# An attention and expert kernel: TensorE's wait for each scores step placed ahead of the last matmul of the attend step before it

## The diff under test

The waits of scores n for n from 3 to 15 move into attend n - 3, ahead of its very last matmul, which is the third one of the product into A3. The product of that step is written out as its three matmuls. Scores 2 keeps its wait where it was. Attend n keeps its own wait on `kn_ready` only in steps 14 and 15.

```diff
--- before.py
+++ after.py
@@ -1915,6 +1915,14 @@
                     uv(c, W[(3 + 2 * i) % 4] if i < TT - 1 else A[3], slice(e * P, (e + 1) * P),
                        slice((i // KE) * HALF, (i // KE + 1) * HALF))
 
+            def scores_ready(b, n):
+
+                pe.wait_ge(kn_ready, 16 * b + n - 1)
+                if n == TH:
+                    pe.wait_ge(k_ready, 2 * b + 2)
+                if n == TT:
+                    pe.wait_ge(q_ready, 2 * b + 2)
+
             def scores(b, n):
 
                 h, j = n // TT, n % TT
@@ -1926,19 +1934,16 @@
                     pe.wait_ge(v_biased, 5)
                 elif n == 1:
                     pe.wait_ge(u_ready, TT * b + 6)
-                else:
-                    pe.wait_ge(kn_ready, 16 * b + n - 1)
-                if n == TH:
-                    pe.wait_ge(k_ready, 2 * b + 2)
-                if n == TT:
-                    pe.wait_ge(q_ready, 2 * b + 2)
+                elif n == 2:
+                    scores_ready(b, n)
                 ks, qs = slice(j * P, (j + 1) * P), slice(h * HALF, (h + 1) * HALF)
                 product(nc, W[n % 2][:, :], k_hi[:, ks], k_lo[:, ks], q_hi[:, qs], q_lo[:, qs], True, True
                         ).then_inc(qk_done, 1)
 
             def attend(b, n):
                 h, j = n // TT, n % TT
-                pe.wait_ge(kn_ready, 16 * b + n + 1)
+                if n + 2 >= 16:
+                    pe.wait_ge(kn_ready, 16 * b + n + 1)
                 if h == 0:
                     pe.wait_ge(v_ready, TT * b + j + 1)
                 for e in range(KE):
@@ -1952,8 +1957,12 @@
                         pe.wait_ge(v_biased, TT * (b + 1))
                         pe.wait_ge(u_ready, TT * (b + 1))
                     es = slice(e * P, (e + 1) * P)
-                    last = product(nc, A[e][:, :], v_hi[:, j, es], v_lo[:, j, es], kn_hi[:, n % KR, :],
-                                   kn_lo[:, n % KR, :], j == 0, j == TT - 1)
+                    nc.tensor.matmul(A[e][:, :], v_lo[:, j, es], kn_hi[:, n % KR, :], start=j == 0, stop=False)
+                    nc.tensor.matmul(A[e][:, :], v_hi[:, j, es], kn_lo[:, n % KR, :], start=False, stop=False)
+                    if e == KE - 1 and n + 3 < 16:
+                        scores_ready(b, n + 3)
+                    last = nc.tensor.matmul(A[e][:, :], v_hi[:, j, es], kn_hi[:, n % KR, :], start=False,
+                                            stop=j == TT - 1)
                     if j == TT - 1 and e < KE - 1:
                         last.then_inc(acc_done, 1)
                 last.then_inc(kv_done, 1)
```

## The computation

```python
uv = silu(xn @ uv_w.T + uv_b)
u, v, base = (uv[..., :E], uv[..., E:2 * E], uv[..., 2 * E:])
base = _rope(base[:, :, None, :] * gamma[None, None] + beta)
q, k = (base[:, :, 0, :], base[:, :, 1, :])
qk = jnp.einsum('bis,bjs->bij', q, k)
kernel = jnp.square(relu(qk / SQRT_S + bias[None]))
out = u * jnp.einsum('bij,bje->bie', kernel, v)
return out @ o_w.T + o_b + shortcut
```

## The kernel as it stood

| | before |
|---|---|
| median of 3 runs | 614.36 us |
| the profiled execution, its own time | 614.61 us |
| span of its trace | 612.7 us |
| TensorE (PE) busy | 598.7 us, 98% |
| weight loads (PEld) busy | 499.9 us, 82% |
| VectorE (DVE) busy | 511.3 us, 83% |
| ScalarE (ACT) busy | 388.5 us, 63% |
| GpSimd (POOL) busy | 298.4 us, 49% |
| granted TensorE clock, mean | 0.997 |

### Its profile

The page is one execution under the profiler, slowest core; times in us unless marked ns, Lnnn a source line. Parts: engine busy times, 40 slices in busy tenths (PEclk is TensorE's granted clock), DMA queues, the critical chain, the costliest instruction groups (busy, mean ns, idle before and its releaser), DMA issues.

```text
span 612.7 us, 9586 instructions
## 1 busy us (share of the span) xinstructions
PE 598.7 (98%) x2912; PEld 499.9 (82%) x2912; DVE 511.3 (83%) x925; ACT 388.5 (63%) x669; POOL 298.4 (49%) x354
## 2 busy tenths in 40 slices
PE   8999999999999999999999999999999999999995
PEld 7778788878888878888878888878888888888884
DVE  6888987888977878977978868899898989887864
ACT  4783545683546582556584424769797978878653
POOL 4871624874204874204874020776464646443431
PEclk9999999999999999999999999999999999999998
DMA  8202322002322012422015205265856557475303
GB/s 272 62 1 70 104 68 70 0 30 74 104 69 69 2 35 68 110 61 68 0 35 172 54 0 172 71 199 163 219 174 155 175 151 227 134 214 157 128 0 103
DMA packets 73858, 61.90 MB, mean 101 GB/s; under 512 B 28896, under 2 KB 69600, under 8 KB 73824
## 3 DMA queue, kind: packets, MB, share of 16 engines
q1 hardware_dynamic: 73120, 60.55, 33.8%
q10 hardware_dynamic: 704, 0.93, 0.5%
HBM read 46.39 MB, written 15.09 MB: 100 GB/s over the span
## 4 chain that ended last, share of the span: by engine, by line
PE 82%; DVE 8%; POOL 3%; issue 3%; ACT 3%; DMA 1%; DVEq 0%; SPq 0%; ACTq 0%; POOLq 0%
PE A L61 14%; PE A L62 14%; PE A L63 14%; PE W L61 9%; PE W L63 8%; PE W L62 8%; PE A L2023 3%; PE A L2024 3%; PE A L2028 3%; PE W L2063 1%; PE W L2060 1%; PE W L2059 1%; PE A L2033 1%; PE A L2037 1%; PE A L2034 1%
## 5 line engine op out<-in xcount | busy, mean ns | idle before, releaser
L923 ACT ACTIVATE kn_hi<-W 128x512 fp32r<-128x512 f32 x64 | 38.1, 596 | 106.2 <-DVE W L1420 106.1
L61 PE MATMUL A<-kn_hi,v_lo 128*128 128x512 f32 x256 | 99.8, 390 | 1.1 <-DVE o L1336 1.1
L63 PE MATMUL A<-kn_hi,v_hi 128*128 128x512 f32 x256 | 99.7, 389 | 0.0
L62 PE MATMUL A<-kn_lo,v_hi 128*128 128x512 f32 x256 | 99.7, 389 | 0.0
L776 POOL TENSOR_TENSOR w_lo<-w_raw,w_hi 128x512 fp32r<-128x512 f32 x32 | 46.2, 1444 | 53.9 <-ACT w_hi L1140 53.9
L1614 DVE TENSOR_TENSOR h_lo<-h,h_hi 128x512 fp32r<-128x512 f32 x64 | 53.5, 837 | 14.8 <-ACT h L1114 14.3
L1113 ACT ACTIVATE h_hi<-A,b1c 128x512 fp32r<-128x512 f32 x64 | 44.0, 687 | 28.8 <-PE A L63 24.9
L61 PEld LDWEIGHTS A<-kn_hi,v_lo 128*128 128x128 f32 x256 | 48.1, 188 | 11.8 <-issue 1.7
L63 PEld LDWEIGHTS A<-kn_hi,v_hi 128*128 128x128 f32 x256 | 48.1, 188 | 10.1
L62 PEld LDWEIGHTS A<-kn_lo,v_hi 128*128 128x128 f32 x256 | 48.0, 188 | 10.1
L1415 DVE SCALAR_TENSOR_TENSOR kt<-W,bias 128x512 f32<-128x512 f32 x64 | 43.8, 685 | 14.6 <-PE W L63 14.3
(11 more groups left out here) (254 smaller groups left out, 1750.4 us busy)
## 6 DMA issues: line engine op xcount, KB each, us to landing
w_raw<-in_w SPq DMA_DIRECT2D x16, 1024.0 KB, 6.6
xres<-in_x SPq DMA_DIRECT2D x8, 512.0 KB, 3.5
x_dram<-xres SPq DMA_DIRECT2D x8, 512.0 KB, 3.0
xf<-x_dram SPq DMA_DIRECT2D x16, 256.0 KB, 5.4
xr<-x_dram SPq DMA_DIRECT2D x16, 256.0 KB, 7.7
out<-xr SPq DMA_DIRECT2D x14, 256.0 KB, 3.4
xin<-in_x SPq DMA_DIRECT2D x3, 1024.0 KB, 5.3
hats_dram<-xhat SPq DMA_DIRECT2D x6, 512.0 KB, 3.0
```

Source lines behind the costliest of these rows:

```text
L61: nc.tensor.matmul(out, w_lo, x_hi, start=start, stop=False)
L62: nc.tensor.matmul(out, w_hi, x_lo, start=False, stop=False)
L63: return nc.tensor.matmul(out, w_hi, x_hi, start=False, stop=stop)
```

## Forecast, written ahead of the run

The prediction took TensorE to bound the kernel where the change acts. It summed 614.4 + 4.1 + 1.2 = 619.7 us, expected some given back in later waits, and forecast 619.2 us, range 616.6 to 620.8.

## Measured

The kernel now needs 0.82% more time.

The changed kernel takes 619.41 us (median of 6 runs, 619.16 to 619.71) against 614.44 us for the kernel before on the same chips (6 runs, 614.06 to 614.76). The ratio is 1.0082, with a 95% interval of 1.007 to 1.0094, so it is 5.0 us slower. The prediction was 619.2 us, in a range of 616.6 to 620.8.

A forecast was written before the change was run, and what follows sets the result against it.

The forecast's parts named there:

- TensorE sets the time there: Attention stages: TensorE is the bound, its matmuls following each other at 0.23 us and the engine busy 98% of the span.
- The large term: Step 12, wait now ahead of attend 9's last matmul and both projections: TensorE stalls in each batch, together 4.1 us.
- The small term: Eight moved waits for late tiles: the last attend matmul runs behind the wait, 0.23 us each, 1.8 us, about 1.2 remaining.
- two of the eight: Step 11 of batches 0 and 3: their 0.23 us delays only eat into the stall at step 12.
- met waits and the repeated wait cost nothing: Attend steps: a repeated wait already met cost nothing, so leaving it out should bring nothing.
- VectorE's own lateness in batch 0: Batch 0: likely swallows one of the small delays of 0.23 us each.
- about 0.5 us is given back in later waits: Later waits of TensorE: some of the loss returns, taking the forecast from 619.7 to 619.2 us.
- The strongest rival: Eight late waits hide the first score's weight load (0.9 us), step 12's stall is recovered: 613.5 us; chance of faster 0.03.

The follow-up runs named there:

- the two part kernels: The changed kernel with step 12's wait left in its old place, 616.38 us; the changed kernel with only step 12's wait moved and the repeated wait restored, 618.13 us.

## Review

### Why the prediction was right

The main cause of the measured 5.0 us is one of the thirteen moved waits. Step 12's wait stood behind two projections (48 matmuls, 5.7 us of work that does not need the tile). It now stands ahead of the last matmul of attend 9, and so ahead of both. VectorE finishes the tile that the wait asks for (kn of step 10) about 0.7 to 1.0 us after that matmul's turn, and TensorE stands still in every one of the four batches. With this wait alone moved the kernel took 618.13 us against 614.42; with all moved but this one it took 616.38 us.

Point by point:

- *That TensorE sets the time there, so an idle stretch on it goes straight into the end.* This held. The changed kernel has the same matmuls at the same clock, the stretch from the first scores to the expert stage grew by 5.4 us in the traces, and from a load early in the expert stage to the end it was 230.95 us before and 230.91 after.
- *The large term, 4.1 us, the stall at step 12.* This held. It was worked out per batch from the start of the last attend matmul, the end of VectorE's tile, 0.05 us of release and 0.11 us for a weight load no longer covered. It came to 1.17, 0.91, 0.91 and 1.15 us. The kernel with only this wait moved lost 1.14, 0.90, 0.88 and 1.17 us. In the changed kernel itself the tile of batch 0 ends at 75.86 and the load starts at 75.92, and the matmul behind the wait is recorded with 0.50 us instead of 0.39.
- *The small term, 0.23 us for each of eight tiles that had been late before.* This held. Before, the last attend matmul was in flight while TensorE waited; now it comes behind the wait. With everything moved but step 12 the kernel lost 2.0 us, 0.25 us for each of the eight.
- *That two of the eight (step 11 in batches 0 and 3) only eat into the stall at step 12.* This held: adding the losses of the two part kernels gives 0.32 us more than the changed kernel lost in batch 0, and 0.29 us more in batch 3, but only 0.05 and 0.03 us more in batches 1 and 2, where step 11 was not late.
- *That met waits and the repeated wait cost nothing.* This held. Moving only the waits of early tiles gave 614.52 us, and leaving out only the repeated wait gave 614.73 us, both without a measurable difference.
- *That VectorE's own lateness in batch 0 swallows one of the small delays, 0.2 us.* This missed. Behind the first half of batch 0, attend 8 waits until VectorE's gate (its product of the bank A0 with u) has read the bank. With everything moved but step 12, the first matmul of attend 8 started 34.08 us after the load of the first scores, against 33.85 before and 33.82 and 33.84 in the two kernels without a moved late wait: the delay of 0.23 us from step 3 came through whole. VectorE's lateness hid nothing, because VectorE itself had stood waiting for TensorE's scores until about 10 us ahead of the gate and then worked on without a gap. The last such wait, in the kernel before and in the one with everything moved but step 12:

```profile
57.81 0.69 DVE L1415 SCALAR_TENSOR_TENSOR kt<-W,bias 128x512 f32<-128x512 f32 x1 [0.30 <-PE W L63]
...
57.50 0.69 DVE L1415 SCALAR_TENSOR_TENSOR kt<-W,bias 128x512 f32<-128x512 f32 x1 [0.30 <-PE W L63]
```

Counted from the load of the first scores that is 22.60 and 22.91 us, so VectorE was itself moved back. TensorE's wait at the gate is recorded with 1.09 us before and 1.00 after, but 1.00 also stands in the kernel that only leaves out the repeated wait, so it is no sign of a delay taken up. Batch 0 lost 0.57 us, of which 0.10 arises without a moved late wait as well; the other 0.47 are two delays of 0.23.
- *That about 0.5 us is given back in later waits.* This missed too. In batches 1 to 3 TensorE's waits at steps 1 and 2 kept their length (0.50 to 0.52 and 0.44 us before and after). The tiles they wait for are made from TensorE's own earlier matmuls, so that they moved back with it is the likely reason. With only step 12's wait moved, the four batches kept 4.09 us of the 4.1.

The two misses are 0.7 us together, and both made the forecast too fast. Without them the sum of terms would have been 619.9 us, and the median is 619.41. That the total came out within 0.2 us, closer than its terms, is luck: in the profiled execution the two misses are made up for by the start, which reached the first scores 0.68 us earlier than in the kernel before. Most of such a difference seems to belong to the execution and not to the kernel: in all six kernels the order of the start times is nearly that in which the profiled execution lay below or above its own kernel's median. How much of the 0.45 us between the 5.42 us of the traces and the 4.97 us of the medians is chance stays open; the interval of the ratio reaches to 5.8 us.

The strongest rival was that the first scores' weight load gets hidden in the eight late waits, and that VectorE gets ahead during the stall at step 12, so that the stall is recovered. The second half did not happen: the 4.09 us stayed. In the first half it was overlooked that the last attend matmul now stands behind the wait as well. The load of the scores is hidden, and the load of the attend matmul is exposed in its place: at 136.73 in the changed kernel, where before the scores' own load stood exposed at 136.02. The Trainium skill ("TensorE: Matmul & The Clock Gate", section "Architectural detail: the array is 16× 32×32, not 1× 128×128") says that TensorE's queue can pull a weight load ahead of matmuls in flight. By that rule the trace agrees where a wait had been met: the projection's first load starts with the attend matmul in front of it, at 75.22 against 75.21, in the kernel with step 12's wait in its old place. Where the wait was not yet met, no load came before the semaphore in any of the traces, neither that of the matmul behind the wait nor those further back.

### What to carry to other kernels

Before a wait is moved up in an in-order queue, write down all the work that stands between its old and its new place, as that work will wait too; here a move that read as "one matmul earlier" was 49 matmuls earlier in one step of sixteen. Then compare, for each instance, the moment the awaited tile is done with the start of the instruction that will now be behind it: instances that are early in both places cost nothing (32 such waits moved: 614.52 us); one that was early at its old place and is late at its new one costs the difference plus an uncovered weight load (0.9 to 1.2 us here); one that was late already costs only the work that used to run while it waited (here one matmul, 0.23 us). An already met wait is no target, since leaving out 56 of them brought nothing.

### What was not expected of the hardware

The time at which TensorE reaches its first scores varies by 1.1 us between the traces (34.53 to 35.62 us), more than the 0.7 us over which the six timed runs of the kernel before spread. The three kernels with waits moved that then came late have the early values (34.53, 34.59, 34.74) and the others the later ones (35.21, 35.26, 35.62), although their code up to that point is the same. This need not be the kernels' doing: in the order of these values the profiled executions took 0.25 and 0.34 us less than their kernel's median, as much as it, and 0.19, 0.32 and 0.49 us more, so an early start went with an execution that was fast for its kernel. The difference is there already at a group of eight transposes of TensorE, which start between 16.85 and 17.92 us, in the same order. No run here tells what makes it.
